# One of two PSUM copies moved to ScalarE, and a normalization moved one iteration later, in an attention and feed-forward kernel

## The diff under test

The second of the two copies of V (psD) is emitted to ScalarE with waits of its own, and TensorE waits for both copies. The normalization of the next group's input is emitted in front of iteration 2 of the feed-forward block in place of iteration 1; the transposes stay in front of iteration 3.

```diff
@@ -459,7 +459,7 @@
                     vslot = VTM + (s % 2) * 1024
-                    wv = list(lnf_done) + [tok_wa1, vt_prev] + fin_seq
+                    wv = list(lnf_done) + [tok_wa1, *vt_prev] + fin_seq
@@ -475,11 +475,13 @@
-                    p.emit("V", lambda v, vslot=vslot: v.tensor_copy(
+                    vtv = p.emit("V", lambda v, vslot=vslot: v.tensor_copy(
                         out=poolB[:, vslot:vslot + 512], in_=psC[:]),
-                           waits=[mt, kt_hist.get(sub_idx - 2)])
-                    vt = p.emit("V", lambda v, vslot=vslot: v.tensor_copy(
-                        out=poolB[:, vslot + 512:vslot + 1024], in_=psD[:]), inc=True)
+                        waits=[mt, kt_hist.get(sub_idx - 2)], inc=True)
+                    vts = p.emit("S", lambda s_, vslot=vslot: s_.copy(
+                        out=poolB[:, vslot + 512:vslot + 1024], in_=psD[:]),
+                        waits=[mt, kt_hist.get(sub_idx - 2)], inc=True)
+                    vt = (vtv, vts)
@@ -507,7 +509,7 @@
-                            waits=[kf, vt] if gH == 0 else (), inc=False)
+                            waits=[kf, *vt] if gH == 0 else (), inc=False)
@@ -873,7 +875,7 @@
                 for it in range(20):
-                    if g8 + 1 < GB and it == 1:
+                    if g8 + 1 < GB and it == 2:
                         pro_norm_next = emit_prologue_norm(g8 + 1, *px_next)
                     if g8 + 1 < GB and it == 3:
                         lnfd_next = emit_prologue_tr(pro_norm_next)
```

More of the change, by code:

```diff
@@ L352, in build_program @@
             kv_first = True
-            vt_prev = None
+            vt_prev = ()
             kf_prev = None
```

## The computation

```python
n = _layernorm(x)
Q, K, V = heads(n, Wq, bq), heads(n, Wk, bk), heads(n, Wv, bv)
Qf = _kernel_feats(Q, P); Kf = _kernel_feats(K, P)   # relu(proj) + 1e-6
KV = jnp.einsum('bhnf,bhnd->bhfd', Kf, V)            # over all tokens of a sequence
Ksum = Kf.sum(axis=2)
denom = jnp.einsum('bhnf,bhf->bhn', Qf, Ksum) + EPS
out = jnp.einsum('bhnf,bhfd->bhnd', Qf, KV) / denom[..., None]
x = x + _layernorm(out @ Wo.T + bo)
n = _layernorm(x)
h = float2fix(pwlin_gelu_basic(float2fix(n @ w1 + b1)))
x = x + _layernorm(float2fix(h @ w2 + b2))
```

## Where the time went without the edit

| | |
|---|---|
| time, median of 2 runs | 8206.77 us (8192.4 to 8221.14) |
| profiled execution, its own time | 8199.32 us |
| its span on the slowest core | 8197.8 us |
| TensorE matmul busy | 4723.7 us, 58% |
| DVE busy | 3426.6 us, 42% |
| ACT busy | 2750.5 us, 34% |
| POOL busy | 1398.3 us, 17% |
| chain that ended last, by engine | DVE 34%, ACT 25%, PE 23%, issue 10%, DMA 5% |
| granted TensorE clock, dies 0 and 1 | 0.719, 0.742 of full speed |

### Its profile

One profiled execution on the slowest core, in us unless ns is written; L12 is line 12 of the kernel. 1 busy time (PEld: TensorE's weight loads), 2 busy tenths in 40 slices (PEclk: granted clock), 3 DMA queues, 4 the chain that ended last, 5 costly groups with the idle time before them and its releaser, 6 DMA issues.

```text
span 8197.8 us, 86081 instructions; the slowest of 8 cores (8152.0 to 8197.8 us)
## 1 busy us (share of the span) xinstructions
PE 4723.7 (58%) x24896; PEld 2639.8 (32%) x24896; DVE 3426.6 (42%) x6804; ACT 2750.5 (34%) x4129; POOL 1398.3 (17%) x1204
## 2 busy tenths in 40 slices
PE   0076666656656565555656655565565756566665
PEld 0043333333334333333323333333333433333332
DVE  1122444444532344444442244444453234444444
ACT  0021333333332333333332133334333223333333
POOL 1000222222210122222220022222221012222222
PEclk9966666677777677777777677777777767777777
DMA  5500111111120111111111011111112011111111
GB/s 172 193 26 31 57 52 52 52 52 57 54 76 16 59 55 54 54 57 54 54 47 62 31 52 52 57 52 52 52 57 77 16 59 55 54 54 54 57 54 47
DMA packets 124030, 475.62 MB, mean 58 GB/s; under 512 B 14742, under 2 KB 14999, under 8 KB 119467
## 3 DMA queue, kind: packets, MB, share of 16 engines
q1 hardware_dynamic: 100268, 369.44, 14.6%
q0 software_dynamic: 23296, 100.67, 3.3%
HBM read 419.72 MB, written 50.33 MB: 57 GB/s over the span
## 4 chain that ended last, share of the span: by engine, by line
DVE 34%; ACT 25%; PE 23%; issue 10%; DMA 5%; DVEq 2%; POOL 1%; ACTq 1%; SPq 0%; POOLq 0%
DVE poolF L944 7%; ACT poolF L230 4%; ACT poolF L934 4%; ACT poolF L939 4%; DVE poolF L948 3%; DVE poolF L952 3%; DVE poolF L821 3%; DVE poolF L217 3%; DVE poolF L967 2%; ACT poolF L956 2%; ACT poolF L960 2%; DMA poolF<-w_d 2%; PE psA L433 2%; PE psT L261 2%; PE psB L433 2%
## 5 line engine op out<-in xcount | busy, mean ns | idle before, releaser
L261 PE MATMUL psT<-idb,poolB 128*128 128x128 bf16 x1536 | 190.2, 302 | 1892.8 <-ACT poolB L791 804.7
L944 DVE TENSOR_SCALAR poolF<-poolF 128x512 f32<-128x512 f32 x512 | 547.0, 1068 | 1306.9 <-ACT poolF L939 1306.9
L963 POOL TENSOR_TENSOR poolF<-poolF 128x512 f32<-128x512 f32 x512 | 650.5, 1270 | 2462.7 <-ACT poolF L960 1933.0
L956 ACT ACTIVATE poolF<-poolF,cb 128x512 f32<-128x512 f32 x512 | 416.3, 813 | 1224.9 <-DVE poolF L952 1224.5
L261 PEld LDWEIGHTS psT<-idb,poolB 128*128 128x128 bf16 x1536 | 146.5, 137 | 1951.0 <-issue 1951.0
L604 PE MATMUL psG<-lnf,wa 128*128 128x256 bf16 x2048 | 361.5, 336 | 551.2 <-ACT poolB L610 545.6
L971 POOL TENSOR_TENSOR poolF<-poolF 128x512 f32<-128x512 f32 x512 | 651.0, 1271 | 74.3 <-POOL poolF L963 1.3
L841 PE MATMUL psA<-w2b,poolB 128*128 128x512 bf16 x1024 | 464.5, 454 | 220.0 <-DVE poolB L826 219.2
L923 PE MATMUL psF<-lnf,w1sb 128*128 128x256 bf16 x3584 | 486.7, 295 | 17.2 <-ACT poolF L939 17.2
L841 PE MATMUL psB<-w2b,poolB 128*128 128x512 bf16 x1024 | 465.7, 455 | 0.0
L841 PE MATMUL psC<-w2b,poolB 128*128 128x512 bf16 x1024 | 460.3, 449 | 0.0
(11 more groups left out here) (178 smaller groups left out, 8107.7 us busy)
## 6 DMA issues: line engine op xcount, KB each, us to landing
w2b<-wsc SPq DMA_DIRECT2D x512, 512.0 KB, 3.5
xbuf<-xin SPq DMA_DIRECT2D x48, 512.0 KB, 4.0
xbuf<-xin POOLq DMA_DIRECT2D x48, 512.0 KB, 5.0
yout<-poolF POOLq DMA_DIRECT2D x32, 512.0 KB, 3.0
yout<-poolF SPq DMA_DIRECT2D x32, 512.0 KB, 2.6
poolF<-w_d SPq DMA_DIRECT2D x16, 512.0 KB
poolF<-w_d POOLq DMA_DIRECT2D x16, 512.0 KB, 6.7
poolF<-w_d SPq DMA_DIRECT2D x8, 1024.0 KB
```

What stands on the lines that cost most here:

```text
L261: ttok = p.emit("T", lambda tt, src_slot=src_slot, dc=dc: tt.transpose(psT[:, dc * 128:(dc + 1) * 128], in_=poolB[:, src_slot + dc * 128:s ...
L944: xi4t = p.emit("V", lambda v, SL_A=SL_A, SL_B=SL_B: v.tensor_scalar(out=pf(SL_B, 512), in0=pf(SL_A, 512), scalar1=4.0, scalar2=4.0 * M1, ...
L956: y0t = p.emit("S", lambda s_, SL_E=SL_E, SL_D=SL_D: s_.activation(out=pf(SL_E, 512), in_=pf(SL_D, 512), func=AF.Gelu, scale=cb[:, CB_1:CB ...
L963: dtk = p.emit("G", lambda g_, SL_A=SL_A, SL_F=SL_F, SL_E=SL_E: g_.tensor_tensor(out=pf(SL_A, 512), in0=pf(SL_F, 512), in1=pf(SL_E, 512), ...
```

## Expected

DVE's copies and clamps were taken to set the time in the first pass while TensorE waits. The copy's 51 us plus the normalization's 8 us made 59 us, from 8206.8 to about 8148 us, range 8095 to 8195.

## Timing with the edit

The kernel now needs 0.57% less time.

| | before | after |
|---|---|---|
| time, median | 8192.24 us (16 runs) | 8149.64 us (17 runs) |
| ratio | | 0.9943, 95% interval 0.9928 to 0.9958 |
| the same change, timed a second time | 8196.48 us (17 runs) | 8127.34 us (6 runs), ratio 0.9908 (0.9881 to 0.9934) |
| profiled execution, its own time | 8199.32 us | 8135.74 us |
| its span on the slowest core | 8197.8 us | 8134.2 us |

The first timing says 34 to 59 us less, the second 54 to 98 us; the two intervals just overlap, from 0.9928 to 0.9934. Single runs of one kernel spread over some 60 us. In many runs one die has a lower granted clock than the other, so a steadier number is the mean span of the dies at a granted clock of 0.748 or more: 8110 and 8103 us for the change in the two timings, and 8170 and 8174 us for the kernel before in the two later timings (the experiments' one and that of the repeat).

What follows compares the result with a forecast made beforehand.

Steps and rivals of the forecast that it cites:

- The copy's term: First pass: moving the psD copy to ACT takes one copy with its gap, 0.80 us, off each of 64 subtiles, 51 us.
- ACT was free enough: First pass: ACT, with one 1.25 us normalization in one subtile, copies psD in 0.79 us and ends before DVE's clamps.
- The clock: First pass: shorter TensorE pauses might spare the slow matmuls behind them, 32 times 1 us, 32 us more, outside the sum.
- The moved normalization: Second pass: 2.66 us removed before iteration 1, about 2.3 put back before iteration 2; 0.3 us for 28 groups, 8 us.
- The way to the other side: Second pass: normalizations delay iteration 3's transposes by 2.66 us, ACT's copy ends late; 75 us lost against 51, about 8231 us.

## Review

### Why the prediction was right, and which terms were off

**The main cause.** TensorE stands still twice in each of the 32 groups of the first pass (one for each subtile of 128 tokens) while DVE copies and clamps what it has made. Moving one of DVE's two copies to ACT shortens both pauses, by 0.63 and 0.69 us, and 0.40 us more come back between them, where the mean granted clock rose from 0.749 to 0.786. The first pass went from 1249 to 1190 us. With the copy moved alone the kernel took 8136.9 us against 8205.5 (ratio 0.9916, 0.9896 to 0.9936); with the copy moved and DVE's run made as long as before by a second copy of psC, it took 8211.0 (1.0011, 0.9992 to 1.0030). On dies at a granted clock of 0.748 or more the mean spans say the same: 8170 us before, 8116 with the copy moved alone, 8166 with the second copy of psC. The gain comes from the shorter run of DVE work while TensorE waits; that the copy now runs on ACT brings nothing by itself.

**The total: right, and its closeness in part luck.** 8148 us forecast, range 8095 to 8195; 8149.6 measured, and 8127.3 in a second timing. The gain forecast was 59 us; by their ratios the two timings give 47 (34 to 59) and 75 (54 to 98). That 8148 and 8149.6 nearly meet is luck in part: the forecast started from 8206.8 us, the median of two executions, where 16 executions later had 8192.2, and the 59 us that it took off are as much above the 43 us between the two medians (8192.2 and 8149.6).

**The copy's term, 64 x 0.80 = 51 us: the mechanism right, the size of each part off.** The forecast took a copy's 0.70 us with its 0.10 us gap, once in each of 64 subtiles. The pauses gave 0.63 + 0.69 = 1.32 us a group, 42 us in place of 51. In subtile 1 the difference is explained: TensorE now waits for two engines, and the second wait stood behind DVE's last token. The issue time there grew from 0.14 to 0.25 us. With ACT's wait put first and nothing else changed it was 0.14 us again and the pause fell to 2.79 us, 0.81 under before's 3.60. A diff that splits a token in two adds a wait, and the forecast had no term for it. The Trainium skill says (Perfetto Trace Analysis, Identifying Dependency Chains) that an instruction that waits for several engines may have extra semaphore instructions in front of it; it gives no price, and the runs here put it at 0.11 us. Times 64 that is 7 of the 9 us. Subtile 0 shows the same in its median group: a pause of 4.99 us before, 4.30 with the split copy, and 4.19 with ACT's wait put first, 0.80 us less. That its mean fell by 0.63 us and not by 0.69 comes from the unusual groups, half of it from those in which the granted clock stood at 0.81 (without them the mean fell by 0.66).

**ACT was free enough: right.** The copy took 0.586 us on ACT, 0.10 us less than on DVE and less than the 0.79 us that the forecast took from an instruction of the same width. It never came last: in the trace of the whole change it ended at least 0.51 us before DVE's last clamp in each of the 512 cases, also in subtile 0, where it waits behind a 1.24 us normalization. The forecast expected one such normalization, but pointed at the first of the group's two, which is over before the copies start; the one in the way is the second.

**The clock: named as a possible extra, not put into the sum; it was real.** The forecast saw that the same eight matmuls took 3.27 us behind a pause and 2.21 us later, and allowed up to 32 us more. The change gave 0.40 us a group, 13 us. That these matmuls are slow because TensorE stood still is shown by a run that left the pause at its length and filled it with 40 transposes nobody reads: the granted clock behind it was 1.00 (the 2.4 GHz level) in place of 0.50 (the 1.2 GHz level), the stretch fell from 9.02 to 7.44 us in the mean, and the kernel took 8140.8 us against 8196.5. The Trainium skill describes the same rule (TensorE: Matmul & The Clock Gate, What's actually happening): the clock is halved by default and activity releases it; the trace agrees. The shorter pause does not keep the clock up: the first microsecond behind it ran at the 1.2 GHz level in 229 of 256 cases, where it was 239 before and 55 with the transposes. It makes the long stretches rare (over 9.25 us in 21 of 256 cases, before in 128; 165 with DVE's run padded again). So the change collected 0.40 us where the transposes gave 1.58. The two misses, 9 us too much for the pauses and 13 us left out for the clock, nearly cancel, which is luck too, and part of why the total came out so close. The last 0.13 us a group, 4 us, lie outside the pauses and the stretch and were not traced.

How much of the slow stretch goes depends on more than the pause's length: with the pauses of the split copy 0.1 us shorter still, by ACT's wait put first, the stretch was 8.68 us, where the other runs with the gain had 8.49 to 8.62. The largest difference is in the last group of each sequence (9.31 us against 8.66 to 8.75). Why a pause of one length lets the clock return sooner than another is open.

**The moved normalization, 0.3 us a group, 8 us: right.** The forecast took 2.66 us off in front of iteration 1 of the feed-forward block and put 2.3 back in front of iteration 2. The trace has -2.67, +3.19 and -0.79 us in the three intervals. The second is larger than 2.3 because the long DVE pass moved into iteration 1, as the forecast thought it might (1.31 us there): that adds 0.9 us there and takes it off in iteration 2. The sum is -0.27 us. With the normalization moved alone the kernel took 8187.7 us against 8205.5 (0.9975, 0.9960 to 0.9990); the intervals account for 7 of those 18 us, and where the remainder would come from, if it is more than scatter, is not settled. The second pass as a whole fell from 6541 to 6523 us in the mean of the cores, 10 us more than the intervals give, and traces that leave the normalization in its place scatter from 6526 to 6547 us.

**The way to the other side** (the normalization fully lost in front of iteration 3's transposes, the copy late on ACT, 8231 us) did not come about: in the chain the copy of the transposes follows directly on DVE's last instruction of iteration 2, and the normalization was long done.

### What to carry to other kernels

Where TensorE waits for another engine in every tile, add up that engine's run of work between TensorE's last matmul and its next one: what leaves this run shortens the pause by its time and its gap (0.80 us here), less what the split costs. When the work is split over two engines, put the wait that ends early first; in the other order each pause was 0.11 us longer here. In the time of the whole kernel that did not show (ratio 0.9913 against 0.9916), since the matmuls between the pauses took 0.13 us more. Price a pause with the matmuls behind it: here 2.4 us of filler inside one pause shortened the first pass by 55 us, nearly as much as taking a copy out of both (59 us).

### What the runs showed that was not expected

- A second semaphore wait behind the last token costs TensorE 0.11 us (issue 0.25 against 0.14 us, pause 2.91 against 2.79 us), though its condition had been met before.
- 40 transposes of 128 columns, 2.41 us of work without use, made the kernel before 0.7% faster (0.9934, 0.9911 to 0.9956).
- Copying 128x512 from PSUM in fp32 to bf16 took 0.586 us on ACT and 0.692 us on DVE.
- When the normalization moved, the long DVE pass (1.36 us, against 0.44 us for the same shape elsewhere) moved from iteration 2 to iteration 1 (1.31 us). It went where GpSimd's work came to lie beside it: in the trace before, a GpSimd instruction runs from 1243.81 to 1245.07 us and the long pass from 1244.01 to 1245.36; after, from 1222.50 to 1223.98 and from 1222.97 to 1224.26. No run here tested this by itself.
